# Key/value stage: half-wise wait for the split weights and one staging buffer, with twelve conversion rounds placed earlier

**Trace summary.** How to read it: one execution, slowest core, us unless ns; L and a number is a source line. 1 busy time by engine, 2 the same in 40 slices (tenths; PEclk the granted TensorE clock), 3 DMA queues, 4 the chain that set the end, 5 groups by cost and what they waited for, 6 DMA issues and landing times.

```text
span 7878.6 us, 66947 instructions; the slowest of 8 cores (7827.8 to 7878.6 us)
## 1 busy us (share of the span) xinstructions
PE 5167.6 (66%) x22772; PEld 2159.9 (27%) x22772; DVE 2497.5 (32%) x2901; ACT 1026.7 (13%) x2798; POOL 197.6 (3%) x260
## 2 busy tenths in 40 slices
PE   2332666666666666666656338888887849888887
PEld 0000222222222222222222113333333303333333
DVE  3433333333333333333355871111112161111113
ACT  1211111111111111111111211111010001111010
POOL 0000000000000000000000000000001000000001
PEclk7666777777777777777777559999999969999999
DMA  2222222222222222222265222223237702322237
GB/s 57 69 70 61 43 43 43 43 43 43 43 43 43 43 43 43 43 43 43 51 104 92 54 43 64 62 56 65 59 68 139 130 5 59 64 54 64 59 72 137
DMA packets 1236520, 474.22 MB, mean 60 GB/s; under 512 B 1000544, under 2 KB 1197280, under 8 KB 1236192
## 3 DMA queue, kind: packets, MB, share of 16 engines
q1 hardware_dynamic: 750816, 276.97, 14.5%
q0 software_dynamic: 219136, 125.85, 12.3%
q10 hardware_dynamic: 266240, 67.13, 4.1%
HBM read 511.81 MB, written 75.50 MB: 75 GB/s over the span
## 4 chain that ended last, share of the span: by engine, by line
PE 53%; DMA 21%; DVE 18%; issue 5%; DVEq 2%; ACT 1%; ACTq 0%; POOL 0%; SPq 0%; POOLq 0%
PE ps_kv L692 18%; PE ps_fp L1041 6%; PE ps_fp L1043 6%; PE ps_fc L1019 6%; PE ps_fc L1020 6%; DMA twb<-wfn 4%; DMA twb<-w2n 4%; DVE trat L79 3%; DMA xf<-xT 3%; DVE tred L326 3%; DMA wph<-wpT 3%; DVEq L51 2%; DVE ffnr L79 2%; DMA wkh<-wqT 2%; DMA wkf<-wqT 2%
## 5 line engine op out<-in xcount | busy, mean ns | idle before, releaser
L1041 PE MATMUL ps_fp<-gh,w2r 128*128 128x512 bf16 x2048 | 799.5, 390 | 312.2 <-DVE ffnr L79 211.5
L1043 PE MATMUL ps_fp<-gl,w2r 128*128 128x512 bf16 x2048 | 798.6, 390 | 0.0
L1019 PE MATMUL ps_fc<-xnh,w1r 128*128 128x512 bf16 x2048 | 779.6, 381 | 16.6 <-DMA w1r<-w1s 16.6
L1020 PE MATMUL ps_fc<-xnl,w1r 128*128 128x512 bf16 x2048 | 778.4, 380 | 0.0
L692 PE MATMUL ps_kv<-xnh,wkh 128*128 128x512 bf16 x1024 | 336.0, 413 | 447.7 <-DVE wkl L79 447.7
L356 PE MATMUL ps_tb<-idnb,tw1n 128*128 128x128 bf16 x683 | 176.4, 258 | 603.2 <-ACT tw1t L64 346.5
L79 DVE TENSOR_TENSOR ffnr<-ffnr,ps_fp 128x512 f32<-128x512 f32 x256 | 176.0, 688 | 1063.7 <-PE ps_fp L1043 1051.2
L356 PE MATMUL ps_ta<-idnb,tw1n 128*128 128x128 bf16 x683 | 176.3, 258 | 336.7 <-DVE tw1n L85 260.4
L79 DVE TENSOR_TENSOR gl<-ggf,gh 128x512 bf16<-128x512 f32 x128 | 88.6, 692 | 952.2 <-ACT gg L96 952.2
L356 PE MATMUL ps_tc<-idnb,tw1n 128*128 128x128 bf16 x682 | 176.2, 258 | 314.3 <-DVE tw1n L85 235.6
L1041 PEld LDWEIGHTS ps_fp<-gh,w2r 128*128 128x128 bf16 x2048 | 204.6, 100 | 620.9 <-issue 405.8
(11 more groups left out here) (125 smaller groups left out, 6331.8 us busy)
## 6 DMA issues: line engine op xcount, KB each, us to landing
w1r<-w1s SPq DMA_DIRECT2D x128, 512.0 KB, 4.2
w2r<-w2s ACTq DMA_DIRECT2D x256, 256.0 KB, 3.8
xf<-xT SPq DMA_DIRECT2D x128, 256.0 KB, 3.0
twb<-wfn POOLq DMA_DIRECT2D x64, 512.0 KB, 6.6
w1s<-tw1t SPq DMA_DIRECT2D x64, 512.0 KB, 4.0
wkf<-wqT SPq DMA_DIRECT2D x64, 512.0 KB, 4.3
twb<-w2n POOLq DMA_DIRECT2D x64, 512.0 KB, 6.2
w2s<-tw1t SPq DMA_DIRECT2D x64, 512.0 KB, 4.4
```

The lines of the kernel that those rows point to most:

```text
L1019: e.matmul(ps_fc[m % 2][:], w, xhk, start=(kc == 0), stop=False)
L1020: ins = e.matmul(ps_fc[m % 2][:], w, xlk, start=False, stop=(kc == NKC - 1))
L1041: e.matmul(psf[:], w, gh[:, gsl], start=(khl == 0), stop=False)
L1043: ins = e.matmul(psf[:], w, gl[:, gsl], start=False, stop=(khl == 7))
```

**Old kernel.**

| what | value |
|---|---|
| time, two runs | 7875.2 and 7885.68 us, median 7880.44 us |
| the profiled execution | 7880.1 us, its trace spans 7878.6 us on the slowest core (core 5) |
| spans of the eight cores | 7827.8 to 7878.6 us |
| TensorE busy, whole span | 5167.6 us (66%) |
| VectorE busy, whole span | 2497.5 us (32%) |
| ScalarE busy, whole span | 1026.7 us (13%) |
| key/value stage (590 to 3,750 us of the span) | 3160 us: TensorE 1919.8, VectorE 1095.6, ScalarE 410.7 us busy; granted clock 0.73 |
| layer norm stage (0 to 590 us) | TensorE 167.2, VectorE 237.6, ScalarE 111.1 us busy |
| first queries and attention (3,750 to 4,900 us, with the ends of its neighbours) | TensorE 648.6, VectorE 601.5, ScalarE 213.5 us busy |

**Task.**

```python
def reference(x, w_qkv, w_proj, b_proj, W_fc, W_proj):   # x: (4, 2048, 2048) f32
    xn = layernorm(x)
    # linear attention, 64 heads of 32
    q, k, v = split(xn @ w_qkv.T)
    q, k = relu(q), relu(k)
    vk  = einsum('bhen,bhdn->bhed', pad_ones(v), k)
    out = einsum('bhed,bhdn->bhen', vk, q)
    out = out[:, :, :-1] / (out[:, :, -1:] + 1e-15)
    att = out_as_tokens @ w_proj.T + b_proj
    # feed-forward with ternary weights (groups of 64: scale = mean|w|, w -> {-1,0,1}*scale)
    h  = square(relu(xn @ ternary(W_fc).T))              # hidden 8192
    return x + att + rms_norm(h) @ ternary(W_proj).T
```

**Patch.** There are three parts.

- TensorE's wait for the split weights goes into the loop over `kc`: ahead of `kc` 0 it waits for the first half of `wkl`, ahead of `kc` 8 for the second. The order of VectorE's own program stays as it was; only the helper `split_iw` is written out in place.
- `kvf` is one buffer instead of a pair. ScalarE's copy for `th` 1 now waits until TensorE has transposed the eight tiles of `th` 0 of the same block.
- Twelve of the 128 rounds move to the layer norm stage: 6 rounds follow each quarter there, not 3. Behind every fourth block of the query stage stand 2 and not 4, and in the first attention stage VectorE does 4, 4, 3 and 3 and not 5, 5, 4 and 4. The key/value stage keeps 5 in each group.

```diff
@@ layer norm: sync, scalar, tensor and vector, in each of the four quarters
-            tern.pump_sync(e, 3)
+            tern.pump_sync(e, 6)
...
-        tern.pump_gpsimd(e, 4 * 3)
+        tern.pump_gpsimd(e, 4 * 6)
@@ key/value stage
-    kvf = Pair("kvf", [128, 1024], F32); cm_kvf = kvf
+    kvf, cm_kvf = sb("kvf", [128, 1024], F32)
@@ vector: the same order, written in place
-        split_iw(0)
         for grp in range(NGRP):
             for which in range(2):
                 iw = 2 * grp + which
-                if which == 1:
-                    split_iw(iw)
+                e.wait_ge(s_wkvb[iw % 2].sem, 16 * (iw // 2 + 1))
+                if iw >= 2:
+                    e.wait_ge(s_kvmm.sem, 2 * (iw - 1))
+                for hf in range(2):
+                    e.wait_ge(s_wkv[iw % 2].sem, 16 * (2 * (iw // 2) + hf + 1))
+                    em.tt(wkl[iw % 2][:, hf * 1024:(hf + 1) * 1024], wkf[:],
+                          wkh[iw % 2][:, hf * 1024:(hf + 1) * 1024],
+                          ALU.subtract).then_inc(s_wkvs.sem, 1)
...
             tern.pump_vector(e, em, 5)
-            if grp < NGRP - 1:
-                split_iw(2 * grp + 2)
@@ tensor
                 iw = 2 * grp + which
-                e.wait_ge(s_wkvs.sem, 2 * (iw + 1))
                 for th in range(2):
                     if grp or which or th:
                         e.wait_ge(s_kve.sem, 2 * iw + th)
                     for kc in range(NKC):
+                        if kc == 0:
+                            e.wait_ge(s_wkvs.sem, 2 * iw + 1)
+                        elif kc == 8:
+                            e.wait_ge(s_wkvs.sem, 2 * iw + 2)
...
                     e.transpose(pst[:, 0:128],
-                                kvf[tt // 8][:, (tt % 8) * 128:(tt % 8) * 128 + 128],
+                                kvf[:, (tt % 8) * 128:(tt % 8) * 128 + 128],
                                 idn[:]).then_inc(s_tpmm.sem, 1)
@@ scalar
+                if grp or which:
+                    e.wait_ge(s_tpmm.sem, iw * NKC)
                 for th in range(2):
                     e.wait_ge(s_kvmm.sem, 2 * iw + th + 1)
-                    if grp or which:
-                        e.wait_ge(s_tpmm.sem, (iw - 1) * NKC + 8 * (th + 1))
+                    if th == 1:
+                        e.wait_ge(s_tpmm.sem, iw * NKC + 8)
                     if which == 0:
-                        em.act(kvf[th][:, :], ps_kv[:],
+                        em.act(kvf[:, :], ps_kv[:],
                                ACT.Relu).then_inc(s_kve.sem, 1)
@@ query stage, first token block, behind m % 4 == 3: all five engines
-                    tern.pump_vector(e, em, 4)
+                    tern.pump_vector(e, em, 2)
@@ attention stage, first token block
-                    tern.pump_tensor(e, {3: 5, 7: 5, 11: 5, 15: 4}[g])
+                    tern.pump_tensor(e, {3: 4, 7: 4, 11: 4, 15: 3}[g])
...
-                    tern.pump_vector(e, em, {3: 5, 7: 5, 11: 4, 15: 4}[g])
+                    tern.pump_vector(e, em, {3: 4, 7: 4, 11: 3, 15: 3}[g])
...
-                tern.pump_scalar(e, em, 19)
+                tern.pump_scalar(e, em, 15)
...
-                tern.pump_sync(e, 20)
+                tern.pump_sync(e, 16)
...
-                tern.pump_gpsimd(e, 17)
+                tern.pump_gpsimd(e, 13)
```

More of the change, by code:

```diff
@@ L483, in _ @@
                         xnf[kc % 2]).then_inc(s_xnc.sem, 1)
-            tern.pump_scalar(e, em, 3)
+            tern.pump_scalar(e, em, 6)
     s_sq.n = NQ * NKC
@@ L508, in _ @@
                      start=False, stop=True).then_inc(s_stat.sem, 1)
-            tern.pump_tensor(e, 3)
+            tern.pump_tensor(e, 6)
     s_stat.n = NQ * (NKC + 1)
@@ L555, in _ @@
             fin_lo(NKC - 1)
-            tern.pump_vector(e, em, 3)
+            tern.pump_vector(e, em, 6)
     s_lnv.n = NQ * (2 + NKC)
@@ L730, in _ @@
                 iw = 2 * grp + which
+                if grp or which:
+                    e.wait_ge(s_tpmm.sem, iw * NKC)
                 for th in range(2):
                     e.wait_ge(s_kvmm.sem, 2 * iw + th + 1)
-                    if grp or which:
-                        e.wait_ge(s_tpmm.sem, (iw - 1) * NKC + 8 * (th + 1))
+                    if th == 1:
+                        e.wait_ge(s_tpmm.sem, iw * NKC + 8)
                     if which == 0:
-                        em.act(kvf[th][:, :], ps_kv[:],
+                        em.act(kvf[:, :], ps_kv[:],
                                ACT.Relu).then_inc(s_kve.sem, 1)
                     else:
-                        em.copy(kvf[th][:, :], ps_kv[:]).then_inc(s_kve.sem, 1)
+                        em.copy(kvf[:, :], ps_kv[:]).then_inc(s_kve.sem, 1)
             tern.pump_scalar(e, em, 5)
@@ L792, in _ @@
                 if tb == 0 and m % 4 == 3:
-                    tern.pump_sync(e, 4)
+                    tern.pump_sync(e, 2)
         s_wq[0].n += NKC * 8
@@ L808, in _ @@
                 if tb == 0 and m % 4 == 3:
-                    tern.pump_gpsimd(e, 4)
+                    tern.pump_gpsimd(e, 2)
         s_wqb[0].n += NKC * 8
@@ L847, in _ @@
                 if tb == 0 and kc == NKC - 1 and m % 4 == 3:
-                    tern.pump_tensor(e, 4)
+                    tern.pump_tensor(e, 2)
         s_qmm.n += NKC * NKC
@@ L859, in _ @@
                 if tb == 0 and m % 4 == 3:
-                    tern.pump_scalar(e, em, 4)
+                    tern.pump_scalar(e, em, 2)
         s_qe.n += NKC
```

**After the run.** The kernel now needs 2.0% less time.

The changed kernel is faster. The ratio of its time to that of the kernel before is 0.980, with a 95% interval of 0.975 to 0.984, so whether it is faster by more or by less than 2% isn't settled. Executions in which the cores of a die ran at a lower clock for long stretches are left out of that ratio, so the times here are of the others; where such a stretch touches the slowest core, stages are read from cores that it did not touch. The times of the changed kernel then are 7735.65, 7742.13 and 7745.86 us, and one more on record took 7748.15 us. The ratio sets the first three against eight executions of the kernel before that took 7875.2 to 7944.75 us, 7901.2 us in the mean; the 7880.44 us of the first table are the median of the two that were known at the time of the prediction.

A forecast was written before the change was run, and what follows sets the result against it. The prediction took each key/value weight block as a serial chain of VectorE subtractions and a load before TensorE starts. Its terms -181 + 43 + 8 = -130 us gave 7750 us, range 7700 to 7805 us.

The forecast's parts named there:

- the wait by halves: Key/value stage: matmuls start behind the first subtraction, 5.65 us earlier in each of 32 blocks, 181 us off the path.
- the single staging buffer: Key/value stage: the `th` 1 copy stands between eighth and ninth transpose, 1.35 us in each of 32 blocks, 43 us added.
- the moved rounds: Twelve rounds moved to layer norm cost 12.84 us each there against 12.16 us where they leave, 8 us added.
- eight of the sixteen steps of the loop over `kc` cover the second half: Key/value stage: eight `kc` steps take over 10 us, covering a second half that comes 5.65 us later.
- The strongest way to a slower kernel: Key/value low-clock spell halves the gain to 90 us; rounds add about 182 us in layer norm, save 97: 7918 us.
- my own price: Key/value stage, second wait ahead of `kc` 1: six matmuls cover 2.6 us per block, 83 us off the stage.
- Both prices: A moved round takes 12.84 us in layer norm and 12.16 us in the query stage, attention taken at the same price.

**Why the prediction was right.**

I forecast 7750 us from a sum of three terms: -181 us for the wait by halves, +43 us for the single staging buffer and +8 us for the moved rounds. The changed kernel took 7735.65 to 7748.15 us, and on cores 0 to 3 the span fell by 136.4 us where the sum was -130.

**The main cause is TensorE's finer wait for the split weights.** TensorE used to wait for both halves of the subtracted weights before the first matmul of each of the 32 weight blocks, and the second half was subtracted 5.85 us behind the first, as both come through one f32 buffer. Now it starts on the first half, and the time from the first subtraction to the first matmul fell from 7.42 to 1.47 us. With this edit alone the key/value stage took 2964.4 us and not 3151.9, 187.5 us less, and the kernel 0.974 of the time before; the whole change, which pays for the single buffer there, gave 146.1 us in that stage. I had priced this step at 181 us from a single block; it measured 32 x 5.95 = 190.

**It is worth all of that because eight of the sixteen steps of the loop over `kc` cover the second half.** The prediction said that these eight take over 10 us and that the second half comes 5.65 us later. With the second wait ahead of the fifth step the stage was still 182 us shorter; with it ahead of the second step it was 19 us shorter.

**The strongest way to a slower kernel was a longer low-clock spell, and it did not come.** It would have halved the gain. With the finer wait alone the matmuls of a block lasted 45.28 us against 45.24 before. In the changed kernel they last 45.04 us, with 9.3 slow matmuls (over 0.45 us each) and not 10.6. TensorE works through the time in which it stood, and the spell is no longer for starting earlier. The worry was sound where the work ahead of the wait runs out: with the second wait ahead of the second step TensorE stood 3.4 us again in a value block, its clock fell back to 1.2 GHz, and a block had 15.2 slow matmuls. There my own price was off too, 83 us against 19: I had valued six early matmuls at the low clock's 2.6 us, but in the end they save six matmuls at the full clock, 1.3 us. That way to a slower kernel also had the rounds add 182 us to layer norm and give back only 97; they measured +147.1 and -137.7.

**The single staging buffer costs what was forecast, about 40 us.** I put the step between the eighth and ninth transpose at 1.35 us, 43 us in all. In the changed kernel the time from a block's last matmul to its last transpose grew by 9.37 - 8.11 = 1.26 us, 40 us in all; with the single buffer alone, by 1.23 us, 39 us in all. Taken together, -190.6 and +40.2 make -150.4, and the stage shows -146.1: the matmuls took 6.6 us less, and the stretches between a value block and the next key block, which the prediction left at nothing, 9.7 us more.

**Moving twelve conversion rounds is nearly neutral.** I put it at +8 us. In the changed kernel layer norm grew by 147.1 us and queries with attention shrank by 137.7, +9.4 in sum; with the rounds moved alone it was +146.9 and -136.4. That is 12.3 us a round where they arrive and 11.5 where they leave. Both prices were set a little high (12.84 and 12.16), by about the same amount, so the difference held.

**Part of the closeness is luck.** The finer wait gave some 10 us more than its term, and about as much was lost between the blocks, where no term stood. And 7750 us starts from two executions with a median of 7880.44 us, while the eight in the ratio took 7901.2 us in the mean; as a ratio the forecast is 0.983 and the measured one 0.980, with an interval of 0.975 to 0.984.

What stays open is why stages that an edit doesn't touch differ from trace to trace (28 us behind the queries with the finer wait alone), and why the 15 stretches between a value block and the next key block do: 1124.3 us in sum before, 1134.0 in the changed kernel, 1124.8 with the finer wait alone, 1135.5 with the single buffer alone, 1149.4 with the second wait ahead of the second step. In the trace of the kernel before, what stands behind the products in them differs by 20 us from core to core (1010.7 to 1030.9 us), so differences of some 10 us may mean nothing; no run here separates the causes.

**What to carry to other kernels.**

Where operands arrive in pieces, wait for each piece ahead of the first instruction that reads it, not for all ahead of the loop, and check by the rows that the work on the first piece lasts longer than the second takes: with four of sixteen steps ahead of the second wait it just did here and gave 182 us, with one it gave 19. A copy that ran beside the critical work with two buffers stands in its path with one, with its whole length and the handover: the 1.02 us copy cost 1.26 us in each of 32 blocks, so the single buffer gave back a fifth of the gain. Work that stops everything wherever it stands, as the conversion rounds do, was not made cheaper by standing elsewhere: twelve of them added 147.1 us in the one place and gave back 137.7 in the other. No run here put them where another engine's wait would hide them.

**What was not expected of the hardware.**

The low clock comes even where TensorE hardly idles. Ahead of a value block it now idles 1.76 us, in the kernel before 7.5 us, and in both the first matmuls step by 0.43 us, at 1.2 GHz. The clock falls during the transposes, whose durations, taken singly, go from 0.30 to 0.45 us in the middle of a row of sixteen. In all 32 value blocks of cores 0 and 1, in either kernel, the granted clock fell 3 to 6.3 us after the first of these transposes and was at half when the matmuls began. Core 0 of the changed kernel, view of windows, up to the eighth transpose and from there to the first matmuls:

```profile
1496.90:1499.90 3.00, 1.91 (x9) 0.87 (x7) 1.75 (x6) 0.00 (x0) 0.00 (x0) 1.00 0.00 0
1499.90:1510.10 10.20, 6.25 (x16) 2.60 (x17) 4.09 (x11) 1.02 (x1) 0.00 (x0) 0.50 0.12 32
```

The Trainium skill, "TensorE: Matmul & The Clock Gate", Part 4, says that the full clock doesn't engage for transposes, and tells of bf16 ones. These rows, of f32 transposes, fit it in that the clock falls while they run, but TensorE also idles 0.21 to 0.43 us ahead of each pair of them, and no run here separates the two.

With the second wait ahead of the second step, a stop of 3.44 us after 2.7 us of matmuls brought a second low-clock spell: the granted clock was 0.51 from 1407.7 to 1411.1 us of that trace, and it had been 1.00 while TensorE stood. In the changed kernel value blocks had 8.4 slow matmuls and not 10.95, worth about 2.5 x 0.21 = 0.5 us in each of 16 blocks, while key blocks stayed at 10.2. Neither part does that alone: with the finer wait alone value blocks had 10.55 and with the single buffer alone 10.4, and why both together do is open.
